# A new order for the head of a two-tile convolution and diffusion kernel

## The chip, the cores and the metric

The kernel runs on one core of one Trainium2 chip. The metric is the device time of one launch in microseconds; less is better. The engines are called PE (matmul), DVE (vector), ACT (scalar), POOL and SP (which issues most DMAs). Each runs its own queue of instructions strictly in order, and they meet only at semaphores.

## The reference

The input x is (8, 32, 32, 64) in float32. Two blocks are added to it one after the other:

```python
x = x + L0(_gn(x))      # group norm over 32 groups of 2 channels, then the diffusion block
x = x + L1(_gn(x))      # group norm, then a ternary 3x3 convolution, relu(y + b)

def L0(h):              # h0 = s0 = h
    g  = relu(bn(dwconv(h, wg)));  g1 = relu(bn(dwconv(h, wg1)))
    gy, gx = sobel(h)
    Dx, Dy = 1/(gy*gy/4 + 1), 1/(gx*gx/4 + 1)
    E = (0.5*(roll(g,1,2) - roll(g,-1,2)) + 0.5*(roll(g1,1,3) - roll(g1,-1,3))) * DT
    ...                 # from g, g1, Dx, Dy: seven coefficient fields
    for _ in range(5):  # h from h, the state before it, and four neighbours
        h, h0 = D*(c0*h0 - 2*E*h + cm_x*roll(h,1,2) + cp_x*roll(h,-1,2)
                   + cm_y*roll(h,1,3) + cp_y*roll(h,-1,3)) + D*(2*DT)*s0, h
    return relu(bn(h))
# L1 needs of its weights: t = 0.7*mean(|W|), the sign of each weight beyond t,
# and alpha = sum(|kept|) / count(kept)
```

## The kernel before, in words

The batch is cut into two tiles of four images (t = 0, 1), each 128 partitions by 2048 elements. The change touches only the head: everything from the load of x to the first diffusion step of tile 0 (step(0, 0)).

The head of a tile consists of these pieces, with the line of the profile in which each appears.

- Group norm: `sum_x` (DVE, L596) sums x, PE adds the sums over partitions (job mean_t), `centre` (DVE, L606) subtracts the mean, `square_of` (ACT) squares, `sum_squares` (DVE, L611) sums, PE adds (job var_t), `scale_s` (DVE) asks ACT for a first inverse root (`rsqrt_first`), refines it with four small operations (L579 to L582), frees the PSUM slot of var_t and scales (L621). Almost every ACT operation has the line L310, so the tiles tell them apart.
- `split_hi` and `split_lo` (L625) cut the normalised tile into a high and a low part, hi_s and lo_s. For tile 0 DVE makes both, for tile 1 ACT makes the high part. PE's `sobel` (L967) multiplies both parts with difference matrices: jobs gy_t_0, gy_t_1, gx_t_0, gx_t_1, a half tile each. ACT squares them out of PSUM (`sobel_square`, coef<-psum 128x1024).
- `reorder` (ACT, ring<-state) lays the tile out for the depthwise convolution; PE transposes it (`to_depthwise`, L938, jobs t2_t_0 and t2_t_1, eight blocks each); ACT takes it out (state<-psum 128x1024). The taps are scaled in place by ACT (`scale_taps`, two operations for each of 16 groups, coef<-coef,scales). PE's `depthwise` (L986, L992) makes a quarter of the result per job, cv_t_0 to cv_t_3; ACT takes it out with a relu (`to_natural`, two operations on 128x512).
- The ternary weights: ACT takes |W| with its sum (job wsum adds it over partitions), `ternary` (DVE) makes the threshold, the count and sum of what is kept, and the ternary weights; PE's job alpha adds count and sum over partitions; DVE forms alpha from it (L864, L865).
- Coefficients: `denominator` and, after ACT's `reciprocal_first` (Ln, then Exp), `newton` and `diffusivities` (DVE, L562 and L703). ACT's `d_of` follows. `divergence`, `over_channels`, `scaled_g` and `source` (DVE, L710 to L758 with L562 between) need all four quarters cv_t_q out of PSUM; `plus_columns`, `minus_columns` and `first_source` follow, the last of them waiting for job gx_1_1.

In step(0, 0) DVE makes five products (`multiply`, L783) into a ring of three buffers, and PE (L1032) first adds `first_two`, then each product. The fourth product waits until PE has added the first.

Every PE job has a number and one of four PSUM slots. `job_table` lists the jobs in the order of PE's queue. A job waits until whoever reads the job before it in the same slot has let it go:

```python
def take(name):
    if uses_before[name]:
        pe.wait_ge(slot_free[slot_of[name]], uses_before[name])
```

Three waits matter beside this one: `to_natural(1, q)` waits for job gx_1_1, `depthwise(t, q)` for the taps of its quarter, and ACT's `reciprocal_first(1)` for job cv_1_3. On ACT, `d_of(0)` stands ahead of `to_natural(0, 2)` and `to_natural(0, 3)`, and waits for the last operation of `diffusivities(0)` (L703, 2048 elements).

Of the kernel before, what the change touches and what calls it, by code (L numbers as in the profile page):

```python
# [14 lines left out]
B, H, W, C = 8, 32, 32, 64  # L15
# [27 lines left out]
def job_table():  # L43

    early = ["mean_0", "var_0", "mean_1", "gy_0_0", "gy_0_1", "t2_0_0", "t2_0_1", "gx_0_0", "var_1", "gx_0_1",
             "cv_0_0", "wsum", "cv_0_1", "cv_0_2", "t2_1_0", "t2_1_1", "cv_0_3"]
    jobs = [(name, i % SLOTS) for i, name in enumerate(early)]

    jobs += [("cv_1_0", 1), ("cv_1_1", 2), ("alpha", 3), ("gy_1_0", 0), ("gy_1_1", 3), ("gx_1_0", 0), ("gx_1_1", 3),
             ("cv_1_2", 1), ("cv_1_3", 2)]

    def halves(name, t):
        return [(f"{name}_{t}_{h}", 2 * t + h) for h in range(2)]  # L60

    for i, (k, t) in enumerate(ORDER):
        if i == 1:
            jobs += [("dv_1_0", 2)] + halves("nat_0", 0) + [("dv_1_1", 3)]
        elif i and ORDER[i - 1][0] < STEPS - 1:
            jobs += halves(f"nat_{ORDER[i - 1][0]}", ORDER[i - 1][1])
        if (k, t) == (STEPS - 2, 1):
            jobs += halves("tx", 0)
        if (k, t) == (STEPS - 1, 1):
            jobs += [("mean2_0", 0), ("var2_0", 1), ("tx_1_0", 0), ("tx_1_1", 1)]  # L70
        jobs += halves(f"acc_{k}", t)
    jobs += [("cf_0_0", 2), ("mean2_1", 0), ("var2_1", 1), ("cf_0_1", 3), ("tb_0_0", 0)]

    quarter_slot = (2, 3, 0, 1)
    for name in ("cf_1_0", "cf_1_1", "tb_0_1", "cf_1_2", "tb_1_0", "cf_1_3", "tb_1_1", "tb_1_2", "tb_1_3"):
        jobs.append((name, 1 if name == "tb_0_1" else quarter_slot[int(name[-1])]))
    return jobs


def network(nc, x, wide_taps, norms, matrices, out_cols, conv_w, out):  # L80
# [11 lines left out]
    with ExitStack() as ctx:  # L92
# [71 lines left out]
        def half(ap, h):  # L164
            return ap[:, h * HALF:(h + 1) * HALF]
# [134 lines left out]
        def _(act):  # L300
# [8 lines left out]
            def copy(dst, src, func=ACT.Copy, **kw):  # L309
                return nc.scalar.activation(dst, src, func, **kw)  # L310

            def rsqrt_first(p, n):

                asked[0] += 1
                act.wait_ge(rs_asked, asked[0])
                then(copy(rs_ln[0:p, 0:n], rs_in[0:p, 0:n], ACT.Ln))
                copy(rs_y[0:p, 0:n], rs_ln[0:p, 0:n], ACT.Exp, scale=-0.5).then_inc(rs_given, 1)

            def square_of(t):
                act.wait_ge(xm_ready, t + 1)  # L320
                copy(wc(square), h_at(t, 0), ACT.Square).then_inc(sq_ready, 1)
# [14 lines left out]
            def reorder(t):  # L336

                act.wait_ge(s_ready, t + 1)
                copy(s_grouped[t].rearrange("p (g a w) -> p g a w", a=CP, w=W),
                     h_at(t, 0).rearrange("p w (a g) -> p g a w", g=CG)).then_inc(s_reordered, 1)  # L340

            def to_depthwise(t, h):

                name = f"t2_{t}_{h}"
                wait_job(act, name)
                groups = slice(h * (CG // 2), (h + 1) * (CG // 2))
                frees(copy(sT[t][:, groups, BT:BT + 128], slot_ap(name).rearrange("p (g r) -> p g r", r=128)), name)

            def scale_taps(groups):

                act.wait_ge(scales_ready, 1)
                for cg in groups:
                    act.wait_ge(taps_in[cg // 4], 16)
                    for conv in range(2):
                        taps = taps_m[:, cg, :, conv, :]
                        copy(taps, taps, ACT.Identity, scale=scales[:, conv, cg:cg + 1]).then_inc(taps_ready, 1)

            def sobel_square(t, g, h):

# [42 lines left out]
            rsqrt_first(128, GROUPS)  # L402
            scale_taps(range(0, 4))
            reorder(0)
            square_of(1)
            scale_taps(range(4, 6))
            sobel_square(0, 0, 0)
            sobel_square(0, 0, 1)
            rsqrt_first(128, GROUPS)
            to_depthwise(0, 0)  # L410
            to_depthwise(0, 1)
            scale_taps(range(6, 8))
            sobel_square(0, 1, 0)
            split_hi(1)
            sobel_square(0, 1, 1)
            act.wait_ge(wl_in, 32)
            copy(wabs, wl, ACT.Abs, accum_out=wred[:, 0:1]).then_inc(wabs_ready, 1)
            scale_taps(range(8, 12))
            reciprocal_first(0)
            scale_taps(range(12, 16))  # L420
            to_natural(0, 0)
            to_natural(0, 1)
            reorder(1)
            wrap(0, 0, s_halo)
            d_of(0)
            to_natural(0, 2)
            to_depthwise(1, 0)
            to_depthwise(1, 1)
            to_natural(0, 3)
            wrap(1, 0, s_halo)  # L430
            act.wait_ge(tern_ready, 1)
            act.wait_ge(zero_ready, 2)
# [106 lines left out]
        def _(dve):  # L539
# [48 lines left out]
            def grouped(ap):  # L588
                return ap.rearrange("p w (g c) -> p w g c", c=2)

            def sum_x(t):

                for h in range(2 - t):
                    dve.wait_ge((x_loaded[t], x_loaded0b)[h], 16)
                    src = half(x_in[0], h) if t == 0 else x_in[1]
                    V.tensor_reduce(gsum[:, t, (0, 4)[h], :], src.rearrange("p (w g c) -> p g w c", g=GROUPS, c=2),  # L596
                                    AX.XY, ALU.add).then_inc(xsum_ready, 1)

            def mean_of(t):
                wait_job(dve, f"mean_{t}")  # L600
# [10 lines left out]
                signal(V.tensor_reduce(gsum[:, t, 2, :], square.rearrange("p (w g c) -> p g w c", g=GROUPS, c=2),  # L611
                                       AX.XY, ALU.add), vsum_ready, t + 1)

            def scale_s(t):
                wait_job(dve, f"var_{t}")
                ask = V.tensor_scalar(rs_in[:, 0:GROUPS], slot_ap(f"var_{t}")[:, 0:GROUPS], 1.0 / PER_GROUP, GN1_EPS,
                                      ALU.mult, ALU.add)
                rsqrt(128, GROUPS, gsum[:, t, 3, :], ask)
                s = grouped(h_at(t, 0))
                leave(f"var_{t}")  # L620
                signal(V.tensor_tensor(s, s, over_w(gsum[:, t, 3, :]), ALU.mult), s_ready, t + 1)  # L621

            def split_lo(t):
# [4 lines left out]
            dve.wait_ge(bn_in, 16)  # L628
            gamma, beta, mean, var = (bn[:, i, :] for i in range(4))
            ask_rsqrt(V.tensor_scalar(rs_in[:, :], var, BN_EPS, None, ALU.add))  # L630
            sum_x(0)
            rsqrt(128, NORMS, var)
            then(V.tensor_tensor(gamma, gamma, var, ALU.mult))
            V.tensor_scalar(scales[:, :, :].rearrange("p v g -> p (v g)"), gamma[:, 0:2 * CG], DT, None, ALU.mult)\
# [8 lines left out]
            signal(V.tensor_copy(shift_hi[32:33, :], shift[32:33, :]), shift_hi_ready, 1)  # L643
            V.tensor_tensor(shift_rows[32:33, :], shift[32:33, :], shift_hi[32:33, :].bitcast(f32), ALU.subtract)\
                .then_inc(shift_ready, 1)
            sum_x(1)
            sum_squares(0)
            scale_s(0)
            signal(V.tensor_copy(wc(s_parts[0][:, :]), h_at(0, 0)), s_hi, 1)
            split_lo(0)  # L650
            mean_of(1)
            centre(1)
            sum_squares(1)
            scale_s(1)
            split_lo(1)

            def ternary():

# [210 lines left out]
            divergence(0)
            channels_made = over_channels(0)  # L870
            g_made = scaled_g(0)
            channels_made()
            g_made()
            source(0)
            columns_made = plus_columns(0)
            dve.wait_ge(outp_in, 16 * 10)
            ask_rsqrt(V.tensor_scalar(rs_in[:, 0:1], outp[:, 3:4], BN_EPS, None, ALU.add))
# [44 lines left out]
        def _(pe):  # L922
# [185 lines left out]
                turns(f"tb_{t}_{i}", [src[:, j * 128:j * 128 + 128] for j in range(16 // out_parts[t])])  # L1108

            pe.wait_ge(mats_in, 16)  # L1110
            pe.wait_ge(xsum_ready, 2)
            mm(take("mean_0")[:, 0:GROUPS], blockm, gsum[:, 0, 0, :], start=True, stop=False)
            mm(slot_ap("mean_0")[:, 0:GROUPS], blockm, gsum[:, 0, 4, :], start=False, stop=True).then_inc(pe_job, 1)
            pe.wait_ge(vsum_ready, 1)
            small("var_0", GROUPS, blockm, gsum[:, 0, 2, :])
            pe.wait_ge(xsum_ready, 3)
            small("mean_1", GROUPS, blockm, gsum[:, 1, 0, :])
            pe.wait_ge(sobel_m_ready, 4)
            sobel(0, 0, 0)
            sobel(0, 0, 1)  # L1120
            to_depthwise(0, 0)
            to_depthwise(0, 1)
            sobel(0, 1, 0)
            pe.wait_ge(vsum_ready, 2)
            small("var_1", GROUPS, blockm, gsum[:, 1, 2, :])
            sobel(0, 1, 1)
            depthwise(0, 0)
            pe.wait_ge(ones_ready, 1)
# [1 line left out]
            small("wsum", 1, ones[:, :], wred[:, 0:1])  # L1130
            depthwise(0, 1)
            depthwise(0, 2)
            to_depthwise(1, 0)
            to_depthwise(1, 1)
            depthwise(0, 3)
            depthwise(1, 0)
            depthwise(1, 1)
            pe.wait_ge(kept_ready, 1)
            small("alpha", 2, ones[:, :], wred[:, 3:5])
            for g in range(2):  # L1140
                for h in range(2):
                    sobel(1, g, h)
# [106 lines left out]
```

## Time and profile before

| | |
|---|---|
| median of three runs | 342.58 us (341.49 to 476.98) |
| profiled execution, device time | 342.63 us |
| its span in the profile | 340.8 us |
| PE busy | 263.7 us, 77% |
| DVE busy | 270.2 us, 79% |
| ACT busy | 137.7 us, 40% |
| POOL busy | 2.8 us, 1% |

The span runs from the first to the last recorded instruction; 1.8 us of the execution's time lie outside it. Busy shares are averages over the whole span, in which the head (the first 121 us) and the steps behind it have different limits.

### The profile page before, as it was taken

The page shows a single profiled execution, that of the slowest core. Times are in us where ns is not written, and L with a number is a line of the kernel's source. Part 1 is how long each engine was busy: PE and PEld are TensorE (multiplying, and loading weights), DVE is VectorE, ACT ScalarE, POOL GpSimd, SP SyncE. Part 2 cuts the span into 40 slices and gives each one's busy share as a digit, 9 for nine tenths or more (in the row PEclk, how much of TensorE's full clock was granted, in tenths as well). Part 3 has the DMA queues.
Part 4 walks back from the last instruction along what each step waited for, and adds up shares of the span by engine and source line. Part 5 has one row for each costly group of instructions (what it writes and reads, how often), then busy time and mean ns, then how long its engine had stood idle before and what let it go on. Part 6 is the DMA issues. An engine that isn't in the chain of part 4 may idle for free. (4 is left out here: it accounts for less than half of the span.)

```text
span 340.8 us, 4181 instructions
## 1 busy us (share of the span) xinstructions
PE 263.7 (77%) x1754; PEld 235.0 (69%) x1754; DVE 270.2 (79%) x223; ACT 137.7 (40%) x198; POOL 2.8 (1%) x20
## 2 busy tenths in 40 slices
PE   0115899599979389999208999999999987768794
PEld 0114788488868377668108899999999976656583
DVE  1987259920399999939999999989999999997911
ACT  3248599984055142060203133242251040452843
POOL 1000000000000000000000000000000000000000
PEclk9999979969999989999757999999999999999899
DMA  7696000000000000000000000000030003000033
GB/s 255 160 430 260 0 2 2 0 0 2 0 0 2 0 0 2 0 0 2 0 0 0 2 0 2 2 0 2 0 125 4 0 0 125 2 0 0 0 125 123
DMA packets 4450, 13.87 MB, mean 41 GB/s; under 512 B 2256, under 2 KB 2256, under 8 KB 3536
## 3 DMA queue, kind: packets, MB, share of 16 engines
q1 hardware_dynamic: 4144, 12.88, 10.3%
q10 hardware_dynamic: 288, 0.72, 0.7%
q8 instruction: 14, 0.23, 0.3%
q14 instruction: 4, 0.03, 0.0%
HBM read 11.50 MB, written 2.10 MB: 40 GB/s over the span
## 5 line engine op out<-in xcount | busy, mean ns | idle before, releaser
L783 DVE TENSOR_TENSOR ring<-coef,state 128x2048 f32<-128x2048 f32 x56 | 124.4, 2286 | 9.2 <-ACT state L310 5.1
L1032 PE MATMUL psum<-mats,ring 128*128 128x128 f32 x896 | 102.9, 274 | 9.9 <-DVE ring L783 9.8
L1032 PEld LDWEIGHTS psum<-mats,ring 128*128 128x128 f32 x896 | 97.8, 141 | 13.5 <-DVE ring L783 13.4
L310 ACT ACTIVATE state<-psum 128x1024 f32<-128x1024 f32 x36 | 34.9, 1024 | 96.2 <-PE psum L1032 68.1
L992 PE MATMUL psum<-coef,state 128*128 128x256 f32 x192 | 45.4, 387 | 0.0
L992 PEld LDWEIGHTS psum<-coef,state 128*128 128x128 f32 x192 | 37.7, 196 | 5.4
L562 DVE SCALAR_TENSOR_TENSOR coef<-coef 128x2048 f32<-128x2048 f32 x15 | 34.4, 2290 | 0.5
L1032 PE MATMUL psum<-mats,first_two 128*128 128x128 f32 x64 | 11.0, 345 | 21.5 <-DVE first_two L562 21.5
L310 ACT ACTIVATE coef<-psum 128x512 f32<-128x512 f32 (+1 forms) x22 | 17.1, 785 | 26.2 <-PE psum L967 15.7
L967 PE MATMUL psum<-hi_s,sobel_m 128*128 128x512 f32 (+2 forms) x48 | 19.5, 412 | 9.4 <-DVE lo_s L625 7.5
L1032 PEld LDWEIGHTS psum<-mats,first_two 128*128 128x128 f32 x64 | 10.1, 185 | 22.1 <-issue 22.1
L1100 PE MATMUL psum<-hi,dense_m 128*128 128x512 f32 x48 | 20.3, 424 | 0.5 <-DVE lo L832 0.5
L1100 PE MATMUL psum<-lo,dense_m 128*128 128x512 f32 x48 | 19.8, 413 | 0.0
L967 PE MATMUL psum<-lo_s,sobel_m 128*128 128x512 f32 (+2 forms) x48 | 18.6, 410 | 0.0
L967 PEld LDWEIGHTS psum<-hi_s,sobel_m 128*128 128x128 f32 x48 | 10.4, 216 | 11.4 <-issue 9.6
L310 ACT ACTIVATE coef<-coef 128x2048 f32<-128x2048 f32 (+1 forms) x8 | 13.8, 1754 | 9.7 <-DVE coef L703 9.6
L310 ACT ACTIVATE coef<-coef,scales 128x384 f32<-128x384 f32 x32 | 16.7, 606 | 0.0
L864 DVE RECIPROCAL wred<-psum 128x1 f32<-128x1 f32 x1 | 0.2, 169 | 20.3 <-PE psum L932 20.3
L938 PE MATMUL psum<-mats,state 128*128 128x128 f32 x128 | 15.6, 276 | 0.3 <-ACT state L310 0.3
L938 PEld LDWEIGHTS psum<-mats,state 128*128 128x128 f32 x128 | 14.6, 144 | 0.6 <-ACT state L310 0.5
L310 ACT ACTIVATE ring<-state 128x2048 f32<-128x2048 f32 x4 | 12.0, 3009 | 7.0 <-DVE state L606 7.0
L837 DVE TENSOR_TENSOR coef<-coef 128x512 f32<-128x512 f32 (+1 forms) x6 | 5.2, 868 | 9.9 <-ACT coef L310 9.8
(121 smaller groups left out, 283.5 us busy)
## 6 DMA issues: line engine op xcount, KB each, us to landing
coef<-in_wide_taps SPq DMA_DIRECT2D x4, 1536.0 KB, 11.4
coef<-in_x SPq DMA_DIRECT2D x2, 1024.0 KB, 5.0
ring<-in_x SPq DMA_DIRECT2D x2, 512.0 KB, 6.7
ring<-in_x SPq DMA_DIRECT2D x1, 1024.0 KB, 9.8
out<-coef SPq DMA_DIRECT2D x2, 512.0 KB, 3.1
out<-coef SPq DMA_DIRECT2D x4, 256.0 KB, 2.9
mats<-in_matrices ACTq DMA_DIRECT2D x1, 384.0 KB, 6.6
bn<-in_norms ACTq DMA_DIRECT2D x1, 320.0 KB, 3.1
```

The costliest lines, as they stand in the source:

```text
L310: return nc.scalar.activation(dst, src, func, **kw)
L562: return V.scalar_tensor_tensor(out=out_ap, in0=in0, scalar=scalar, in1=in1, op0=op0, op1=op1)
L783: V.tensor_tensor(wc(ring[:, slot, :]), wc(coef[:, t, a, :]), h_at(t, k, dw, dc), ALU.mult)\
L837: V.tensor_tensor(part(coef[:, t, 3, :], t, h), part(coef[:, t, 0, :], t, h), part(coef[:, t, 2, :], t, h), ALU.add).then_inc(sum_ready, 1)
L864: then(V.reciprocal(wred[:, 5:6], slot_ap("alpha")[:, 1:2]))
L938: ins = nc.tensor.transpose(dst[:, j * 128:j * 128 + 128], src, ident)
L967: ins = mm(dst[:, bank * BANK + to * C:bank * BANK + (to + count) * C], sobel_m[:, m, :], part[:, frm * C:(frm + count) * C], start=(i == ...
L992: ins = mm(to, sT[t][:, cg, dy * BT:dy * BT + 128], taps_m[:, cg, dy, :, :].rearrange("p v n -> p (v n)"), start=False, stop=(dy == 2), sk ...
L1032: ins = mm(slot_ap(name)[:, (j % 8) * 128:(j % 8) * 128 + 128], src[:, j * 128:j * 128 + 128], ident, is_transpose=True, start=first and j ...
L1100: ins = mm(to, dense_m[:, b, dy, :], rows[:, j0 + b:j0 + b + 4, dy * BT:dy * BT + 128], start=(n == 0), stop=(n == len(steps) - 1))
```

## The change

1. PSUM slots and the order of the jobs are written out. Job var_1 moves ahead of t2_0_0, cv_0_3 and alpha move ahead of t2_1_0. Alpha's slot is now 0, between cv_0_2 and gy_1_0; before it was 3.
2. x of tile 1 is summed in two halves. The first follows the squares' sum of tile 0 where it stood ahead of it; the second is made while ACT works on the inverse root of tile 0.
3. ACT's order: square_of(1) moves behind the first of the Sobel squares, scale_taps(6, 8) and split_hi(1) behind all four of tile 0, rsqrt_first for tile 1 behind to_depthwise(0, *), reorder(1) ahead of to_natural(0, 0), to_natural(0, 3) ahead of to_depthwise(1, *).
4. `reorder` walks both operands in the order w, a, g: the read is contiguous in runs of 64, the write goes in steps of 128 elements, where before the write was contiguous and the read went in steps of 66.
5. DVE's order: split_lo(1) behind `ternary`; the wait for job alpha and its two small operations behind `source(0)`, where they stood ahead of `divergence(0)`.

```diff
-    early = ["mean_0", "var_0", "mean_1", "gy_0_0", "gy_0_1", "t2_0_0", "t2_0_1", "gx_0_0", "var_1", "gx_0_1",
-             "cv_0_0", "wsum", "cv_0_1", "cv_0_2", "t2_1_0", "t2_1_1", "cv_0_3"]
-    jobs = [(name, i % SLOTS) for i, name in enumerate(early)]
-
-    jobs += [("cv_1_0", 1), ("cv_1_1", 2), ("alpha", 3), ("gy_1_0", 0), ("gy_1_1", 3), ("gx_1_0", 0), ("gx_1_1", 3),
-             ("cv_1_2", 1), ("cv_1_3", 2)]
+    early = [("mean_0", 0), ("var_0", 1), ("mean_1", 2), ("gy_0_0", 3), ("gy_0_1", 0), ("var_1", 1), ("t2_0_0", 2),
+             ("t2_0_1", 3), ("gx_0_0", 0), ("gx_0_1", 1), ("cv_0_0", 2), ("wsum", 3), ("cv_0_1", 3), ("cv_0_2", 0),
+             ("cv_0_3", 1), ("alpha", 0), ("t2_1_0", 2), ("t2_1_1", 3), ("cv_1_0", 1), ("cv_1_1", 2), ("gy_1_0", 0),
+             ("gy_1_1", 3), ("gx_1_0", 0), ("gx_1_1", 3), ("cv_1_2", 1), ("cv_1_3", 2)]
+    jobs = list(early)
...
-                copy(s_grouped[t].rearrange("p (g a w) -> p g a w", a=CP, w=W),
-                     h_at(t, 0).rearrange("p w (a g) -> p g a w", g=CG)).then_inc(s_reordered, 1)
+                copy(s_grouped[t].rearrange("p (g a w) -> p w a g", a=CP, w=W),
+                     h_at(t, 0).rearrange("p w (a g) -> p w a g", g=CG)).then_inc(s_reordered, 1)
...
             reorder(0)
-            square_of(1)
             scale_taps(range(4, 6))
             sobel_square(0, 0, 0)
+            square_of(1)
             sobel_square(0, 0, 1)
-            rsqrt_first(128, GROUPS)
             to_depthwise(0, 0)
             to_depthwise(0, 1)
+            rsqrt_first(128, GROUPS)
+            sobel_square(0, 1, 0)
+            sobel_square(0, 1, 1)
             scale_taps(range(6, 8))
-            sobel_square(0, 1, 0)
-            split_hi(1)
-            sobel_square(0, 1, 1)
             act.wait_ge(wl_in, 32)
             copy(wabs, wl, ACT.Abs, accum_out=wred[:, 0:1]).then_inc(wabs_ready, 1)
+            split_hi(1)
             scale_taps(range(8, 12))
             reciprocal_first(0)
             scale_taps(range(12, 16))
+            reorder(1)
             to_natural(0, 0)
             to_natural(0, 1)
-            reorder(1)
             wrap(0, 0, s_halo)
             d_of(0)
             to_natural(0, 2)
+            to_natural(0, 3)
             to_depthwise(1, 0)
             to_depthwise(1, 1)
-            to_natural(0, 3)
...
-            sum_x(1)
             sum_squares(0)
-            scale_s(0)
+            sum_x(1, 0)
+            scale_s(0, lambda: sum_x(1, 1))
...
             scale_s(1)
-            split_lo(1)
...
             denominator(0)
             ternary()
+            split_lo(1)
             newton(0)
             diffusivities(0)
 
+            divergence(0)
+            channels_made = over_channels(0)
+            g_made = scaled_g(0)
+            channels_made()
+            g_made()
+            source(0)
             wait_job(dve, "alpha")
             then(V.reciprocal(wred[:, 5:6], slot_ap("alpha")[:, 1:2]))
             ins = V.tensor_tensor(wred[:, 7:8], slot_ap("alpha")[:, 0:1], wred[:, 5:6], ALU.mult)
             ins.then_inc(alpha_ready, 1)
             dve.wait_ge(alpha_ready, 1)
             leave("alpha")
-            divergence(0)
-            channels_made = over_channels(0)
-            g_made = scaled_g(0)
-            channels_made()
-            g_made()
-            source(0)
...
             sobel(0, 0, 0)
             sobel(0, 0, 1)
+            pe.wait_ge(vsum_ready, 2)
+            small("var_1", GROUPS, blockm, gsum[:, 1, 2, :])
             to_depthwise(0, 0)
             to_depthwise(0, 1)
             sobel(0, 1, 0)
-            pe.wait_ge(vsum_ready, 2)
-            small("var_1", GROUPS, blockm, gsum[:, 1, 2, :])
             sobel(0, 1, 1)
...
             depthwise(0, 2)
+            depthwise(0, 3)
+            pe.wait_ge(kept_ready, 1)
+            small("alpha", 2, ones[:, :], wred[:, 3:5])
             to_depthwise(1, 0)
             to_depthwise(1, 1)
-            depthwise(0, 3)
             depthwise(1, 0)
             depthwise(1, 1)
-            pe.wait_ge(kept_ready, 1)
-            small("alpha", 2, ones[:, :], wred[:, 3:5])
             for g in range(2):
                 for h in range(2):
                     sobel(1, g, h)
```

## Rows read from the trace of the kernel before

**Rows 1.** Waits of DVE, 50 to 135 us: line, releaser, total, times, longest.

```profile
DVE wred L864 <- PE psum L932: 20.3, 1, 20.3
```

**Rows 2.** Timeline of PE, 60 to 123 us: start, length, instructions [idle before <-releaser].

```profile
68.66 3.67 PE L938 MATMUL psum<-mats,ring 128*128 128x128 f32 x16 [4.57 <-ACT ring L310]
...
90.37 0.48 PE L967 MATMUL psum<-hi_s,sobel_m 128*128 128x512 f32 x1
...
100.20 0.28 PE L967 MATMUL psum<-lo_s,sobel_m 128*128 128x64 f32 x1
102.66 0.45 PE L986 MATMUL psum<-shift_rows,ones_r 128*128 128x512 f32 x1 [2.18 <-ACT first_two L310]
...
119.31 3.47 PE L1032 MATMUL psum<-mats,first_two 128*128 128x128 f32 x16 [5.18 <-DVE first_two L562]
```

**Rows 3.** Timeline of DVE, 58 to 142 us.

```profile
58.74 9.27 DVE L562 SCALAR_TENSOR_TENSOR coef<-coef 128x2048 f32<-128x2048 f32 x4
68.05 2.29 DVE L703 TENSOR_TENSOR coef<-coef 128x2048 f32<-128x2048 f32 x1
...
91.19 2.16 DVE L710 TENSOR_TENSOR coef<-coef 128x1920 f32<-128x1920 f32 x1
...
112.28 2.28 DVE L758 TENSOR_TENSOR coef<-coef 128x2048 f32<-128x2048 f32 x1
...
121.40 11.10 DVE L783 TENSOR_TENSOR ring<-coef,state 128x2048 f32<-128x2048 f32 x5
132.41 9.26 DVE L562 SCALAR_TENSOR_TENSOR coef<-coef 128x2048 f32<-128x2048 f32 x4
```

**Rows 4.** Timeline of DVE, 8 to 26 us.

```profile
8.73 1.22 DVE L596 TENSOR_REDUCE gsum<-ring 128x32 f32<-128x1024 f32 x1 [0.49 <-DMA ring<-in_x]
...
18.21 2.28 DVE L611 TENSOR_REDUCE gsum<-ring 128x32 f32<-128x2048 f32 x1
...
22.10 0.19 DVE L579 TENSOR_TENSOR rs_t<-rs_y 128x32 f32<-128x32 f32 x1 [0.63 <-ACT rs_y L310]
...
23.00 2.29 DVE L621 TENSOR_TENSOR state<-state,gsum 128x2048 f32<-128x2048 f32 x1
```

**Rows 5.** Timeline of PE, 34 to 44 us.

```profile
34.02 0.39 PE L967 MATMUL psum<-lo_s,sobel_m 128*128 128x512 f32 x1
...
43.17 0.47 PE L967 MATMUL psum<-hi_s,sobel_m 128*128 128x512 f32 x1 [1.88 <-ACT state L310]
```

**Rows 6.** Timeline of ACT, 14 to 75 us.

```profile
14.22 1.91 ACT L310 ACTIVATE ring<-state 128x2048 f32<-128x2048 f32 x1 [5.51 <-DVE state L606]
...
42.02 1.92 ACT L310 ACTIVATE state<-psum 128x1024 f32<-128x1024 f32 x2
...
46.76 1.91 ACT L310 ACTIVATE hi_s<-state 128x2048 fp32r<-128x2048 f32 x1
...
50.13 4.16 ACT L310 ACTIVATE coef<-coef,scales 128x384 f32<-128x384 f32 x8
54.69 2.00 ACT L310 ACTIVATE coef<-coef,minus 128x2048 f32<-128x2048 f32 x1 [0.40 <-DVE coef L562]
56.72 1.91 ACT L310 ACTIVATE coef<-coef 128x2048 f32<-128x2048 f32 x1
...
62.59 0.57 ACT L310 ACTIVATE coef<-psum 128x512 f32<-128x512 f32 x1
...
64.50 4.11 ACT L310 ACTIVATE ring<-state 128x2048 f32<-128x2048 f32 x1
...
70.37 3.71 ACT L310 ACTIVATE coef<-coef 128x2048 f32<-128x2048 f32 x2 [1.16 <-DVE coef L703]
```

**Rows 7.** Two stretches: length, busy time of each engine, PEclk (granted share of full clock), DMA.

```profile
44.00:47.40 3.40, 3.40 (x11) 2.84 (x10) 1.41 (x1) 3.40 (x6) 0.00 (x0) 0.50 0.02 5
68.70:74.70 6.00, 6.00 (x23) 5.46 (x24) 1.64 (x1) 4.84 (x8) 0.00 (x0) 0.50 0.00 0
```

More of the change, by code:

```diff
@@ L589, in grouped, with sum_x @@
                 return ap.rearrange("p w (g c) -> p w g c", c=2)
[L591 to L597, printed above, removed]
+            def sum_x(t, h):
+                dve.wait_ge(x_loaded[t] if t or h == 0 else x_loaded0b, 16)
+                V.tensor_reduce(gsum[:, t, (0, 4)[h], :], half(x_in[t], h).rearrange("p (w g c) -> p g w c", g=GROUPS, c=2),
+                                AX.XY, ALU.add).then_inc(xsum_ready, 1)
             def mean_of(t):
@@ L612, in sum_squares, with scale_s @@
                                        AX.XY, ALU.add), vsum_ready, t + 1)
-            def scale_s(t):
+            def scale_s(t, meanwhile=lambda: None):
                 wait_job(dve, f"var_{t}")
-                ask = V.tensor_scalar(rs_in[:, 0:GROUPS], slot_ap(f"var_{t}")[:, 0:GROUPS], 1.0 / PER_GROUP, GN1_EPS,
-                                      ALU.mult, ALU.add)
-                rsqrt(128, GROUPS, gsum[:, t, 3, :], ask)
+                ask_rsqrt(V.tensor_scalar(rs_in[:, 0:GROUPS], slot_ap(f"var_{t}")[:, 0:GROUPS], 1.0 / PER_GROUP, GN1_EPS,
+                                          ALU.mult, ALU.add))
+                meanwhile()
+                rsqrt(128, GROUPS, gsum[:, t, 3, :])
                 s = grouped(h_at(t, 0))
@@ L630, in _ @@
             ask_rsqrt(V.tensor_scalar(rs_in[:, :], var, BN_EPS, None, ALU.add))
-            sum_x(0)
+            sum_x(0, 0)
+            sum_x(0, 1)
             rsqrt(128, NORMS, var)
@@ L1110, in _, with group_mean @@
             pe.wait_ge(mats_in, 16)
-            pe.wait_ge(xsum_ready, 2)
-            mm(take("mean_0")[:, 0:GROUPS], blockm, gsum[:, 0, 0, :], start=True, stop=False)
-            mm(slot_ap("mean_0")[:, 0:GROUPS], blockm, gsum[:, 0, 4, :], start=False, stop=True).then_inc(pe_job, 1)
+            def group_mean(t):
+                pe.wait_ge(xsum_ready, 2 * t + 2)
+                mm(take(f"mean_{t}")[:, 0:GROUPS], blockm, gsum[:, t, 0, :], start=True, stop=False)
+                mm(slot_ap(f"mean_{t}")[:, 0:GROUPS], blockm, gsum[:, t, 4, :], start=False, stop=True).then_inc(pe_job, 1)
+            group_mean(0)
             pe.wait_ge(vsum_ready, 1)
             small("var_0", GROUPS, blockm, gsum[:, 0, 2, :])
-            pe.wait_ge(xsum_ready, 3)
-            small("mean_1", GROUPS, blockm, gsum[:, 1, 0, :])
+            group_mean(1)
             pe.wait_ge(sobel_m_ready, 4)
```

## The prediction

> **What bounds the kernel now.** I read the waits first. In the head one row stands out: DVE stands still for 20.3 us until job alpha is done [rows 1]. The busy shares say DVE is the fullest engine, yet here it does nothing. The DVE timeline shows what is queued behind that wait: the whole chain from `divergence(0)` at 91.19 to the first step at 121.40 and `newton(1)` at 132.41, with no gap [rows 3]. What DVE needs for `divergence(0)` itself is only the last quarter of tile 0, which ACT has out of PSUM long before. The PE timeline then shows why alpha is late (it is queued behind tile 1's first two quarters, done just before 90.37) and what else hangs on PE: tile 1's four Sobel jobs (90.37 to 100.5), then cv_1_2 and cv_1_3 from 102.66, and then 5.18 us of idleness until the first step's source comes at 119.31 [rows 2]. So DVE is late by its order, and PE has slack of about 5 us at the end of the head. Behind 132.41 the work is not touched; I follow the change until `newton(1)` starts and carry the difference on.
>
> **Tile 0's statistics (gain 1.0).** Before, 2.2 us of sum stood ahead of `sum_squares(0)`, which started at 18.21. ACT's square ends at 16.13 [rows 6]; now the sum starts there, ends at 18.4, and PE's answer is there 0.8 later (20.49 to 21.28, where the small operation that asks ACT starts, 0.82 before the row at 22.10) [rows 4]. The first half of x's sum, 1.22, lies in those 0.8 and sticks out by 0.4; the second, 1.22, lies over ACT's inverse root, which before was a wait of 0.63, and sticks out by 0.6. Then the four small ones, 0.90 [rows 4]: 18.45 + 1.22 + 0.25 + 1.22 + 0.90 = 22.0, against 23.00. Everything up to the Sobel jobs shifts by 1.0. gy_0_0 ended at 34.4 [rows 5], now 33.4; gy_0_1, 14 matmuls of the 48 that take 10.1 in [rows 2], ends at 36.4.
>
> **Tile 1's statistics (loss).** The new place of square_of(1) is behind a Sobel square that waits for gy_0_0. ACT has the squares at 33.4 + 0.95 + 1.9 = 36.25, and DVE's sum of them, 2.3, ends at 38.55. PE has var_1 ahead of the transposes now, so behind that wait stand t2_0_0, t2_0_1, gx_0_0, gx_0_1 and all of depthwise: PE idles from 36.4 to 38.55, where before it ran on. Then 0.5 for var_1, 1.9 for the transposes: 40.95. ACT waits for them in order (its last copy ends at 42.0, 0.96 each [rows 6]) and only then gives the inverse root, 0.5, DVE refines, 0.90, and lets the slot go at 43.5. gx_0_1 has that slot: 43.5 + 2.1 (10 matmuls) = 45.7.
>
> From gx_0_1 on ACT is the limit. One Sobel square, split_hi and |W| take 3.37 together (46.76 to 50.13), four groups' half of 4.16 is 2.05, eight operations 4.1, Ln and Exp 3.95 (54.69 to 58.63) [rows 6]. `reciprocal_first(0)` ends at 45.7 + 3.4 + 2.05 + 4.1 + 3.95 = 59.2, where it ended at 58.63. DVE's `denominator`, `ternary` (wsum follows cv_0_0, about 51.7, plus 4) and the moved split_lo(1), 2.3, end at 58.0 and hide below it; should they not, each us over 59.2 counts fully.
>
> The clock makes this later. A PE stop of 1.88 us at 43.17 was followed by 3.4 us at a granted 0.50, which is 1.2 GHz, the lower level [rows 5, 7]. The new stop of 2.1 us has the same length. Sixteen transposes took 3.67 there, a block 0.23 against 0.12 at full level (10 matmuls of the Sobel kind scale alike), so I charge 0.48 of the low stretch: 1.6 us. The ends are 0 and 2.9 (6.0 us low as after 68.70 [rows 7]); I take 1.6 because the stop is like the shorter one's. Inverse root and its copies follow: Exp ends at **60.8**.
>
> **When tile 0's coefficients can start.** From Exp's end it was 0.1 + 9.3 + 2.3 = 11.7 to the end of L703 [rows 3]: 72.5. Then `d_of(0)`, 3.65, two quarters of 0.955 each (62.59 to 64.50 is two) [rows 6] and 0.1: **T = 78.1**, and `divergence(0)` starts, 13 us before 91.19. The reorder's new form has no row: no operation of ACT here only writes in large steps. Below lies 1.91, a contiguous copy, above 4.11, as now [rows 6], and I would take the upper. It costs nothing either way: behind Exp, 4.1 of taps, the reorder, 1.9 and 0.75 must fit into the 11.7 that DVE needs, which holds up to 4.9. The moved taps hide too (the last are ready at 65, when cv_0_2 ends at about 65).
>
> **Where the 13 us go.** Alpha now sits in slot 0, behind cv_0_2, which ACT reads only behind `d_of(0)`, and ahead of gy_1_0. So PE stops with cv_0_3 done (about 71) until 77.1. That alone is harmless: transposes at the low level, 3.7, and two quarters of 5.6 (four banks from 102.66 to 113.9 are two quarters) with 1 us more for the clock end at 93.4. But gy_1_0 needs alpha's slot, and DVE lets it go only behind `source(0)`: 21.1 us from `divergence(0)` (91.19 to 112.28) [rows 3] and 0.5 for the small ones, T + 21.65 = 99.75. PE stands for 6.4 us with all of tile 1's remainder behind it: four Sobels 10.1, then the wait of 2.2 for ACT, two quarters 11.25 [rows 2]. After stops of 4.57 and 5.18 PE ran at the low level, for 6.0 us in the first case [rows 7], and the source's 16 transposes at 119.31 took 3.47 against 1.8 [rows 2]. I charge the Sobels 2.0, between 0 and 2.9. gx_1_1 ends at G = 99.75 + 10.1 + 2.0 = **111.85**, before at 100.5.
>
> The Trainium skill, page TensorE: Matmul & The Clock Gate, section What's actually happening, says that the throttled state is the default and activity releases it. By that rule each of the three new stops is paid for again in clock; without it G would be 108.3 and the kernel 2.7 us faster than before, which is the first rival. The rows above speak for the rule.
>
> DVE reaches `first_source` at about T + 26.4 = 104.5 and waits for gx_1_1 there. Then `denominator(1)` waits for ACT's shifted copy, G + 4.0 (100.5 to 104.45 before), and takes 2.3: the first product starts at G + 6.35 = 118.2, 3.2 before 121.40. Even this is lost: PE ends cv_1_3 only at G + 13.4, adds the source, 1.8, and the first product, 1.75, at G + 16.95. The fourth product waits for that and ends at G + 19.25, the fifth at G + 21.5. **`newton(1)` starts at 133.35**, against 132.41 [rows 3]: 0.9 later. PE's idle 5.18 at the end of the head is gone; that was the slack in which the loss had to fit. reciprocal_first(1), behind cv_1_3, ends at G + 18.4 and stays hidden.
>
> **Sum.** The profiled execution took 342.63 (span 340.8 and 1.8 outside), 0.05 over the median of the runs. 342.63 + 0.9 = 343.5.
>
> **Rivals.** (1) *The clock holds.* If neither the stop before var_1 nor that before gy_1_0 drops the clock, T is 76.5, G 108.25, newton(1) 129.75: 342.63 - 2.7 = 339.9. Against it: every stop of over 1.8 us in the head before a resumption was followed by a low stretch, except the 2.18 at 102.66 [rows 2]. (2) *Slower, by clock:* the level stays low all through the Sobels. 10.1 becomes 19, the ends of tile 1's quarters follow, and newton(1) starts 7 us later than forecast: 350.5. It decides from a low stretch of over 6.0, the longest that a row shows with PE at work [rows 7]. A milder form, with 2.9 for each charge, gives T 79.4, G 114.05, newton(1) 135.55 and 345.8. (3) *Alpha's slot doesn't hold PE*, because DVE's reading or PE's order lies otherwise than I read it. Then gx_1_1 ends at 93.4 + 10.1 = 103.5, cv_1_3 at 116.9, the first product is added at 120.5 and newton(1) starts at 125: 335.2, faster by over 2%. Only the code speaks against it, but plainly. (4) *The change does not do what it says*, L710 staying near 91: for that another wait would have to end last there, and the only one left, for the last quarter, ended before 81. I give it no chance of its own.
>
> **How the numbers follow.** Forecast with its clock cases between 341.5 and 345.8: 0.66. Rival 1, 338.5 to 341.5: 0.18. Rival 3: 0.07. Rival 2 in full: 0.04; small errors of the sum in queue order upward, to 348: 0.05. The range runs from 338.5 to 346.5. Two per cent is 6.9 us, about what a measurement of this kernel can tell from no change; only rival 3 passes it downwards (below 335.7), only rival 2 upwards: 0.06 faster, 0.89 within, 0.05 slower.
>
> **What would show it.** Right: L710 starts near 78 instead of 91.19; the first PE L967 of tile 1 starts near 99.7 with some 6 us of idleness released by DVE's small write, at PEclk 0.5; DVE idles before first_source (7 us) and within the ring; PE idles some 2 us before var_1. newton(1) within 2 us of 133. Wrong: gy_1_0 right behind cv_1_1 (rival 3); L710 later than 81, which would mean that reciprocal_first(0) or the reorder lies on the path.

## The result and the profile after

The changed kernel takes 345.12 us (median of four, 344.47 to 345.73), the kernel before 342.08 us (median of four) in the same comparison. One of these four executions of the kernel before was slow, at 476.98 us; the ratio leaves it out and goes by the median of the other three, 341.58. It is 1.0104, with a 95% interval of 1.008 to 1.0127. So the changed kernel is 1% slower (3.5 us), a difference that is measured clearly and is within 2%. The forecast was 343.5, with 338.5 to 346.5 as the range. The profiled execution of the changed kernel took 345.73 us; its span is 343.9, 3.1 above the 340.8 of before.

The waits of the changed kernel in the first 140 us show what came in the place of DVE's one wait of 20.3 [rows 1]: columns as there.

```profile
DVE first_two L561 <- PE psum L966: 8.4, 1, 8.4
PE psum L966 <- DVE wred L565: 7.1, 1, 7.1
PE psum L931 <- ACT ring L309: 6.6, 1, 6.6
DVE gsum L608 <- ACT ring L309: 6.5, 2, 6.3
DVE coef L708 <- ACT ring L309: 5.8, 1, 5.8
DVE ring L781 <- PE psum L1031: 5.7, 1, 5.7
```

DVE now waits in four shorter pieces (5.8, 8.4, 1.7 and 5.7 us) that sum to 21.7, and PE has two stops that it did not have, 6.6 ahead of alpha and 7.1 ahead of gy_1_0. The piece of 1.7 is in the timeline below, at 116.43. L565 is the small write with which DVE lets a slot go, here alpha's.

The timeline of DVE in the changed kernel, 36 to 140 us, answers to [rows 3]:

```profile
36.77 2.29 DVE L608 TENSOR_REDUCE gsum<-ring 128x32 f32<-128x2048 f32 x1 [6.33 <-ACT ring L309]
...
43.49 0.19 DVE L578 TENSOR_TENSOR rs_t<-rs_y 128x32 f32<-128x32 f32 x1 [3.67 <-ACT rs_y L309]
...
60.43 9.27 DVE L561 SCALAR_TENSOR_TENSOR coef<-coef 128x2048 f32<-128x2048 f32 x4 [1.34 <-ACT coef L309]
...
77.85 2.16 DVE L708 TENSOR_TENSOR coef<-coef 128x1920 f32<-128x1920 f32 x1 [5.82 <-ACT ring L309]
...
98.93 0.16 DVE L869 RECIPROCAL wred<-psum 128x1 f32<-128x1 f32 x1
...
112.43 2.29 DVE L561 SCALAR_TENSOR_TENSOR first_two<-coef,state 128x2048 f32<-128x2048 f32 x1 [8.42 <-PE psum L966]
116.43 2.29 DVE L561 SCALAR_TENSOR_TENSOR coef<-coef 128x2048 f32<-128x2048 f32 x1 [1.71 <-ACT coef L309]
118.76 6.70 DVE L781 TENSOR_TENSOR ring<-coef,state 128x2048 f32<-128x2048 f32 x3
131.19 4.49 DVE L781 TENSOR_TENSOR ring<-coef,state 128x2048 f32<-128x2048 f32 x2 [5.73 <-PE psum L1031]
135.60 9.26 DVE L561 SCALAR_TENSOR_TENSOR coef<-coef 128x2048 f32<-128x2048 f32 x4
```

`divergence(0)` (its first line is L708 here) starts at 77.85, 13.3 us before the 91.19 of before. The first product (L781) starts at 118.76, only 2.6 before 121.40, and `newton(1)` at 135.60, 3.2 after 132.41 [rows 3]. So 13.3 us are won, and 16.5 are lost again between the two rows.

PE's timeline of the changed kernel, 39 to 130 us, answers to [rows 2] and shows where:

```profile
39.11 0.41 PE L931 MATMUL psum<-gsum,mats 128*128 128x32 f32 x2 [2.35 <-DVE gsum L608]
...
76.89 0.56 PE L931 MATMUL psum<-wred,ones 128*128 128x2 f32 x2 [6.58 <-ACT ring L309]
...
99.56 0.76 PE L966 MATMUL psum<-hi_s,sobel_m 128*128 128x512 f32 x1 [7.07 <-DVE wred L565]
...
112.05 0.28 PE L966 MATMUL psum<-lo_s,sobel_m 128*128 128x64 f32 x1
114.51 0.45 PE L985 MATMUL psum<-shift_rows,ones_r 128*128 128x512 f32 x1 [2.18 <-ACT first_two L309]
114.80 4.44 PE L991 MATMUL psum<-coef,state 128*128 128x256 f32 x12
...
119.29 2.75 PE L991 MATMUL psum<-coef,state 128*128 128x256 f32 x12
...
127.49 1.91 PE L1031 MATMUL psum<-mats,first_two 128*128 128x128 f32 x16
```

Tile 1's Sobels start at 99.56 (before 90.37) and end at 112.3 (before 100.5). The wait of 2.18 behind them is the same as before. But the twelve matmuls after it take 4.44 us where the next twelve take 2.75. The source comes straight behind cv_1_3 at 127.49; the idle 5.18 of [rows 2] is gone.

The clock in three stretches of the changed kernel, columns as in [rows 7]:

```profile
92.60:99.50 6.90, 0.00 (x0) 0.00 (x0) 6.72 (x7) 0.00 (x0) 0.00 (x0) 0.68 0.00 0
99.60:112.30 12.70, 12.70 (x48) 10.48 (x48) 4.37 (x3) 3.08 (x3) 0.00 (x0) 0.77 0.00 0
114.50:118.80 4.30, 4.29 (x14) 3.45 (x14) 2.56 (x3) 2.77 (x3) 0.00 (x0) 0.63 0.02 4
```

PE does nothing in the first, and the granted clock falls in it: it is 1.00 until 95 and 0.50, which is 1.2 GHz, from 96 on (a row below). In the second, 48 matmuls take 12.7 us instead of 10.1; the granted clock is 0.50 until 105.2 and 0.99 from there. In the third it is low again, from about 115.5 on.

### The profile page after: what moved, and what is told of

Same layout as the page of the kernel before. It is cut to its first block and busy times, and to the rows that moved or that the text cites. A ratio compares the mean times of both kernels' runs of the same rounds, so it can differ in the third digit from the quotient of the medians.

```text
span 343.9 us, 4185 instructions
## 1 busy us (share of the span) xinstructions
PE 266.0 (77%) x1756; PEld 237.3 (69%) x1756; DVE 270.5 (79%) x224; ACT 137.4 (40%) x198; POOL 2.8 (1%) x20
## 5 line engine op out<-in xcount | busy, mean ns | idle before, releaser
L781 DVE TENSOR_TENSOR ring<-coef,state 128x2048 f32<-128x2048 f32 x56 | 124.5, 2287 | 14.9 <-PE psum L1031 9.6
L1031 PE MATMUL psum<-mats,ring 128*128 128x128 f32 x896 | 101.7, 273 | 7.7 <-DVE ring L781 7.5
L966 PE MATMUL psum<-hi_s,sobel_m 128*128 128x512 f32 (+2 forms) x48 | 21.6, 454 | 12.8 <-DVE wred L565 7.1
L966 PEld LDWEIGHTS psum<-hi_s,sobel_m 128*128 128x128 f32 x48 | 11.8, 246 | 15.5 <-issue 13.3
L1031 PE MATMUL psum<-mats,first_two 128*128 128x128 f32 x64 | 9.4, 311 | 16.4 <-DVE first_two L561 16.4
L1099 PE MATMUL psum<-hi,dense_m 128*128 128x512 f32 x48 | 20.3, 424 | 0.5 <-DVE lo L830 0.5
L966 PE MATMUL psum<-lo_s,sobel_m 128*128 128x512 f32 (+2 forms) x48 | 20.3, 444 | 0.0
L1031 PEld LDWEIGHTS psum<-mats,first_two 128*128 128x128 f32 x64 | 8.7, 164 | 16.7 <-issue 16.6
L966 PEld LDWEIGHTS psum<-lo_s,sobel_m 128*128 128x128 f32 x48 | 11.7, 243 | 2.1
```

Of the source, the lines that this page charges most:

```text
L781: V.tensor_tensor(wc(ring[:, slot, :]), wc(coef[:, t, a, :]), h_at(t, k, dw, dc), ALU.mult)\
L966: ins = mm(dst[:, bank * BANK + to * C:bank * BANK + (to + count) * C], sobel_m[:, m, :], part[:, frm * C:(frm + count) * C], start=(i == ...
L1031: ins = mm(slot_ap(name)[:, (j % 8) * 128:(j % 8) * 128 + 128], src[:, j * 128:j * 128 + 128], ident, is_transpose=True, start=first and j ...
L1099: ins = mm(to, dense_m[:, b, dy, :], rows[:, j0 + b:j0 + b + 4, dy * BT:dy * BT + 128], start=(n == 0), stop=(n == len(steps) - 1))
```

## The experiments

The theory that stands behind the forecast has two parts. **Slot:** DVE's early start is worth nothing, because alpha's slot, let go only behind `source(0)`, holds PE and with it tile 1. **Clock:** each stop of PE is paid for again at 1.2 GHz. The rivals are that tile 1's later statistics are the whole loss, and that the bound of the head was DVE's wait itself. Ratios are to the kernel before, run on the same chip with each group (median 341.39 for the first four, 340.82 for the last four). The changed kernel was measured only in the first comparison, so its 345.12 is set against medians from other chips; where it matters, the difference of the two ratios is given too. The start of `newton(1)` in the profiled executions is the more direct measure of what a change in the head does.

**1. The slot is let go early.** The changed kernel, with alpha read ahead of `divergence(0)`:

```diff
+            wait_job(dve, "alpha")      # and the two operations, and leave("alpha")
             divergence(0)
...
             source(0)
-            wait_job(dve, "alpha")      # and the two operations, and leave("alpha")
```

> The changed kernel with one thing undone: DVE reads alpha and lets its slot go ahead of divergence(0), as before the change. Slot theory (PE stands because alpha's slot is let go only behind source(0)): the stop of 7.07 us ahead of gy_1_0 goes, tile 1's Sobels start near 92.5 instead of 99.56 and keep the full clock, gx_1_1 ends near 102.6 instead of 112.3, newton(1) starts at 124 to 126 instead of 135.6: 333.5 to 336 us, faster than before the change by about 2%. Rival (the loss of 3 us is the later statistics of tile 1, and the slot only moves idleness about): newton(1) stays near 135 and the time near 345.

Measured: 335.62 us, ratio 0.9822 (0.9782 to 0.9862). The rows are from DVE's timeline at 78 us and at 121, and from PE's:

```profile
78.17 0.17 DVE L863 RECIPROCAL wred<-psum 128x1 f32<-128x1 f32 x1 [5.52 <-PE psum L931]
...
78.74 2.16 DVE L708 TENSOR_TENSOR coef<-coef 128x1920 f32<-128x1920 f32 x1
...
121.00 4.49 DVE L781 TENSOR_TENSOR ring<-coef,state 128x2048 f32<-128x2048 f32 x2 [4.05 <-PE psum L1031]
125.41 9.26 DVE L561 SCALAR_TENSOR_TENSOR coef<-coef 128x2048 f32<-128x2048 f32 x4
```

```profile
106.01 0.45 PE L985 MATMUL psum<-shift_rows,ones_r 128*128 128x512 f32 x1 [2.18 <-ACT first_two L309]
106.30 2.75 PE L991 MATMUL psum<-coef,state 128*128 128x256 f32 x12
```

`divergence(0)` starts even 0.9 later than in the changed kernel, and `newton(1)` 10.2 earlier, at 125.41. The four Sobels end 2.18 before 106.01, at 103.8, 8.5 earlier than in the changed kernel, and cv_1_2 ran at full clock. So the place of three tiny operations is worth 9.5 us of the median (9.6 by the two ratios), and tile 1's statistics, unchanged here, are not the main loss. This kernel is also close to what the third rival of the prediction described, a slot that does not hold PE: its sum had the Sobels end at 103.5, `newton(1)` at 125 and the time at 335.2. The end of the Sobels was expected at 102.6; it came 1.2 later, 0.6 of it because this profiled execution was already that much later in Exp, and most of the rest because cv_1_0 ran longer at the low level (3.72 us instead of 2.89).

**2. The stop stays, the clock is held.** The changed kernel, with 28 matmuls whose results nobody reads:

```diff
             depthwise(1, 1)
+            pe.wait_ge(s_lo, 2)
+            for i in range(28):
+                mm(psum[:, 0, BANK:2 * BANK], sobel_m[:, 0, :], s_parts[0][:, 0:BANK], start=True, stop=True, ...)
             for g in range(2):
```

> The changed kernel, and PE fills its stop ahead of gy_1_0 with 28 extra matmuls (512 columns each, 0.233 us at full clock, 6.5 us) into the unused second bank of alpha's slot; nobody reads them. The wait for the slot stays as it is. Clock theory (the stop is paid for twice, the second time because PE resumes at 1.2 GHz): the four Sobel jobs take 10.1 us instead of 12.7, and the low stretch in cv_1_2 behind them may go too: newton(1) 2.6 to 4.4 us earlier, 340.7 to 342.5 us. Rival (the level does not follow PE's stops): same time as the changed kernel, 345.1, or later if 28 matmuls run into the wait's end.

Measured: 340.94 us, ratio 0.9997 (0.9971 to 1.0023), 4.2 us below the changed kernel's median (3.7 by the two ratios). The three stretches that answer to those above (the stop, the Sobels, cv_1_2):

```profile
92.60:99.50 6.90, 6.10 (x27) 4.58 (x25) 6.72 (x7) 0.00 (x0) 0.00 (x0) 1.00 0.00 0
99.60:109.70 10.10, 10.10 (x48) 8.42 (x48) 4.41 (x3) 3.08 (x3) 0.00 (x0) 1.00 0.00 0
111.90:115.60 3.70, 3.70 (x17) 3.29 (x18) 1.99 (x2) 2.75 (x3) 0.00 (x0) 1.00 0.02 4
```

gy_1_0 starts at 99.59, as in the changed kernel (99.56), so the wait is untouched. The 48 matmuls take 10.1 us instead of 12.7, and the low stretch behind the 2.18 wait is gone as well; `newton(1)` starts at 131.29, 4.3 earlier. With its clock held from this stop on, the changed kernel is equal to the one before. So the clock behind the stop is worth as much as the whole measured loss; the time that PE stands (7.1 us) is what ate the gain. This reading rests on the one execution that has a profile (339.76 us). The ten range from 339.38 to 342.79, so it is not shown that both low stretches are gone in each of them.

**3. Tile 1's square in its old place.**

```diff
             scale_taps(range(4, 6))
+            square_of(1)
             sobel_square(0, 0, 0)
-            square_of(1)
```

> The changed kernel with square_of(1) ahead of the first Sobel square instead of behind it; the rest as changed. If the place of tile 1's square sets the start of tile 0's coefficients, as the prediction has it: PE does not stop for var_1 (2.35 us before), gx_0_1 ends 3.5 us earlier, Exp ends near 56.8 instead of 60.3, divergence(0) starts near 74.4 instead of 77.85, and as everything behind it is rigid, newton(1) starts at 132.1 and the time is 341.6 us, equal to before the change. Rival (the early part has slack, only the slot matters): below 1 us of gain.

Measured: 342.04 us, ratio 1.0015 (0.9993 to 1.0037), 3.1 us below the changed kernel. From DVE's timeline:

```profile
32.59 2.29 DVE L608 TENSOR_REDUCE gsum<-ring 128x32 f32<-128x2048 f32 x1 [2.06 <-ACT ring L309]
...
40.08 0.19 DVE L578 TENSOR_TENSOR rs_t<-rs_y 128x32 f32<-128x32 f32 x1 [3.06 <-ACT rs_y L309]
...
56.94 9.27 DVE L561 SCALAR_TENSOR_TENSOR coef<-coef 128x2048 f32<-128x2048 f32 x4 [1.33 <-ACT coef L309]
...
131.91 9.27 DVE L561 SCALAR_TENSOR_TENSOR coef<-coef 128x2048 f32<-128x2048 f32 x4
```

The sum comes 4.2 earlier, `newton(0)` 3.5, `newton(1)` 3.7 (131.91 against 135.60). PE had no stop before var_1, and its clock was 1.00 all through 36.6 to 43.6. The early part has no slack: what ACT's order loses at 34 us arrives at 135. So this loss, too, is as large as the net loss of the change; slot (10.2 us at `newton(1)` in experiment 1), clock (4.3) and square (3.7) overlap in part, and the slot is the largest.

**4. DVE's move alone, in the kernel before.**

```diff
-            wait_job(dve, "alpha")      # and the two operations, and leave("alpha")
             divergence(0)
...
             source(0)
+            wait_job(dve, "alpha")      # and the two operations, and leave("alpha")
```

> The kernel before with only DVE's part of the change: alpha is read behind source(0). DVE gets rid of its wait of 20.3 us and starts divergence(0) near 80.4 instead of 91.2. Slot theory: alpha is in slot 3 here, and gy_1_1 needs it, so PE stops behind gy_1_0 from 93.3 until 101.9; with 2.4 us of low clock gx_1_1 ends near 111.5 and newton(1) starts at 133 to 135.2 instead of 132.4: 342.7 to 345 us. Rival (the 20.3 us wait of DVE was the bound of the head): newton(1) starts some 8 to 11 us earlier, 331 to 334 us.

Measured: 344.74 us, ratio 1.0074 (1.0042 to 1.0106). DVE's and PE's timelines:

```profile
79.92 2.16 DVE L710 TENSOR_TENSOR coef<-coef 128x1920 f32<-128x1920 f32 x1 [8.76 <-ACT ring L310]
```

```profile
101.63 0.77 PE L967 MATMUL psum<-hi_s,sobel_m 128*128 128x512 f32 x1 [8.57 <-DVE wred L566]
...
113.70 4.44 PE L992 MATMUL psum<-coef,state 128*128 128x256 f32 x12
```

DVE starts 11.3 us earlier, and the kernel is slower; `newton(1)` is at 134.50, within the expected 133 to 135.2. The stop is now ahead of gy_1_1, whose slot 3 alpha has here: another slot, the same mechanism. The ten runs fall into two groups: seven at 344.35 to 345.43 with a mean granted clock of 0.935, and three at 342.08 to 342.25 with 0.945. In the profiled execution, one of the seven, cv_1_2 again takes 4.44. The medians of the groups lie 2.9 us apart. The profiled one has two low stretches that are missing in other kernels' profiles: this one, 1.7 us by the difference of 4.44 and 2.75, and one near the end, 1.6 us (see *Behind `newton(1)`* below). Together they could be the 2.9; since the three have no profile of their own, this stays an inference.

**5. Alpha off both critical places.** The changed kernel:

```diff
-             ("t2_0_1", 3), ... ("cv_0_1", 3), ("cv_0_2", 0), ("cv_0_3", 1), ("alpha", 0), ("t2_1_0", 2), ...
+             ("t2_0_1", 3), ... ("cv_0_1", 3), ("alpha", 1), ("cv_0_2", 0), ("cv_0_3", 1), ("t2_1_0", 2), ...
...
             split_lo(1)
+            wait_job(dve, "alpha")      # and the two operations, and leave("alpha")
             newton(0)
...
             depthwise(0, 1)
+            pe.wait_ge(kept_ready, 1)
+            small("alpha", 2, ones[:, :], wred[:, 3:5])
             depthwise(0, 2)
             depthwise(0, 3)
-            pe.wait_ge(kept_ready, 1)
-            small("alpha", 2, ones[:, :], wred[:, 3:5])
```

> The changed kernel with alpha taken off both queues' critical places: its job behind cv_0_1 in slot 1, its reading behind split_lo(1), where DVE waited 1.34 us for Exp anyway. PE's stop ahead of alpha (6.6 us at 70.3) moves: the transposes of tile 1 run at 70, and PE then waits for ACT until about 78.7 before cv_1_0 (two us earlier than 80.6), at low clock at first. Slot theory: gx_1_1 near 101.5, newton(1) at 123 (earlier reading alone gave 125.4), 332 to 334 us. Rival (only the late release costs, the job's own place is free): as with the early reading alone, 335.6.

Measured: 334.05 us, ratio 0.9781 (0.9746 to 0.9817). It is 1.6 us below the first experiment's median, just above the 332 to 334 that was expected. The intervals of the two ratios overlap, so this small difference rests on the profiles: `newton(1)` is at 123.99 against 125.41. PE's timeline shows why it isn't more:

```profile
70.38 1.91 PE L937 MATMUL psum<-mats,ring 128*128 128x128 f32 x16
78.95 0.77 PE L985 MATMUL psum<-shift_rows,ones_r 128*128 128x512 f32 x1 [6.66 <-ACT state L309]
79.51 4.59 PE L991 MATMUL psum<-coef,state 128*128 128x256 f32 x12
```

The stop of 6.6 has only changed its place: now PE waits for ACT, which takes the transposed halves out behind `d_of(0)`, and pays for it with 1.8 us of clock in cv_1_0.

**6. Both corrections.** Experiments 5 and 3 together.

> As the early alpha job, and square_of(1) ahead of the first Sobel square. If the two losses are separate links of one chain, they add: newton(1) another 3.7 us earlier, near 119.3, and 328 to 330.5 us. Rival (with PE's stop gone the early part has slack): as with the early alpha job alone.

Measured: 331.99 us, ratio 0.9719 (0.967 to 0.9767). Again below the previous one, but by 2.1 us and not by 3.7, and above the expected 328 to 330.5. DVE's `divergence(0)` came 3.7 earlier (74.20 against 77.92), `newton(1)` only 1.6 (122.36 against 123.99). The difference is clock, in PE's timeline:

```profile
75.79 5.15 PE L991 MATMUL psum<-coef,state 128*128 128x256 f32 x12
...
101.97 4.03 PE L991 MATMUL psum<-coef,state 128*128 128x256 f32 x12
```

cv_1_0 is a little slower than in experiment 5, and the stretch behind the 2.18 wait is at the low level here (4.03), where in experiment 5 it was not. Together the two cost 1.8 us more than in experiment 5; the expectation had nothing for them.

**7. PSUM emptied before `d_of(0)`.** Experiment 6, and:

```diff
-            d_of(0)
             to_natural(0, 2)
             to_natural(0, 3)
             to_depthwise(1, 0)
             to_depthwise(1, 1)
+            d_of(0)
```

> As both together, and ACT takes the last two quarters of tile 0 and tile 1's transposed halves out of PSUM before d_of(0) instead of behind it. divergence(0) can start when L701 ends, near 69, but its second part waits for d_of(0), near 74.4; cv_1_0 starts near 70 instead of 75. The DVE chain is then the longer one: newton(1) near 113.3, 322 to 326 us. Rival (d_of's place is free, since DVE needs it as much as the quarters): within 1 us of both together.

Measured: 324.46 us (323.09 to 324.75), ratio 0.9493 (0.9454 to 0.9532). DVE's and PE's timelines:

```profile
68.64 2.16 DVE L708 TENSOR_TENSOR coef<-coef 128x1920 f32<-128x1920 f32 x1 [0.69 <-ACT ring L309]
...
74.03 2.23 DVE L712 TENSOR_TENSOR coef<-ring 128x1984 f32<-128x1984 f32 x1 [2.96 <-ACT coef L309]
```

```profile
69.67 0.45 PE L985 MATMUL psum<-shift_rows,ones_r 128*128 128x512 f32 x1 [1.52 <-ACT state L309]
```

The waits of 5.82 on DVE and 6.66 on PE are 0.69 and 1.52. DVE pays 2.96 for `d_of(0)` in the middle of `divergence(0)`, as expected. `newton(1)` starts at 114.27, 21.3 us before the changed kernel. This beats both kernels by 5% and more.

**8. The kernel before with alpha early, and nothing else.** Its job behind cv_0_1 in slot 3, its reading ahead of `newton(0)`.

> The kernel before with one thing changed: alpha's job behind cv_0_1 (slot 3), read ahead of newton(0). Nothing of the change is in it. Slot theory: DVE starts divergence(0) at 80.4 instead of 91.2 and PE does not stop; PE's end of the head then sets newton(1), near 121.7 instead of 132.4: 330.5 to 332.5 us. That would be below the changed kernel with the early alpha job, so that the rest of the change is worth nothing without square_of(1)'s old place. Rival (the new order of statistics, taps and reorder is what makes the gain possible): above 335.

Measured: 329.97 us, ratio 0.9674 (0.9632 to 0.9716). DVE's timeline:

```profile
110.00 11.31 DVE L784 TENSOR_TENSOR ring<-coef,state 128x2048 f32<-128x2048 f32 x5
121.23 2.29 DVE L563 SCALAR_TENSOR_TENSOR coef<-coef 128x2048 f32<-128x2048 f32 x1
```

As in the kernel before, DVE does not wait inside the first step, and the row at 121.23 is `newton(1)`, 11.2 us earlier than there. This is 4.1 us below experiment 5, which has all of the change with alpha early, and 2.0 below experiment 6. So the rest of the change (statistics, square, taps, reorder, slots) is a loss by itself as it was made. Whether it becomes a gain in experiment 7 is not shown: that one also moves `d_of(0)`, and no run has that move in the kernel of experiment 8.

## Why the prediction was right, and what it missed

- **What bounds the head.** Right. DVE's wait of 20.3 was an effect of its order, and the slack on PE was what could be spent. Experiment 4 shows that taking the wait away alone gives no gain, experiments 1 and 8 that letting alpha go early does.
- **Tile 0's statistics, 1.0.** L619, the scaling, starts at 21.93, forecast 22.0. Right.
- **Tile 1's statistics.** The sum was forecast to end at 38.55; it starts at 36.77 and ends at 39.06. PE's stop was 2.35 (forecast 2.1), and `newton(0)` starts at 60.43, where Exp was put at 60.8. The clock's charge of 1.6 belonged there: 40.0 to 43.7 ran at a granted 0.57. Experiment 3 shows the loss of this part as 3.7 us at `newton(1)`.
- **T.** Forecast 78.1; L708 starts at 77.85. The reorder in its new form takes 3.78 and 3.82 us instead of 4.11 and hid, as said.
- **The slot.** The release was forecast at T + 21.65 = 99.75; gy_1_0 starts at 99.56 after a stop of 7.07. Shown by experiments 1 and 4. Rival 3, a slot that does not hold PE, fell here; experiment 1 shows that its sum was sound for a kernel in which the slot is free.
- **The clock behind the stop.** Charged 2.0; the 48 matmuls took 12.7 instead of 10.1, that is 2.6. gx_1_1 ended at 112.3 against the forecast 111.85. The low stretch ended at 105.2, in the middle of the Sobels, so rival 2 in full fell too. The Trainium skill, page TensorE: Matmul & The Clock Gate, section What's actually happening, says that the throttled state is the default and that activity releases it. For this stop the trace agrees: the granted clock falls to 0.50 while PE stands and is back at 105.2, with PE at work since 99.56. Rival 1, the clock that holds, fell; experiment 2 gives the price of the clock from this stop on, 4.3 us at `newton(1)` and 3.7 to 4.2 in the medians.
- **The term that was mis-sized** is the one behind gx_1_1, "then the wait of 2.2 for ACT, two quarters 11.25". I took the two quarters at full clock because the only row with this stop, at 102.66, was followed by full clock [rows 2]; among the rivals it even stands as the exception among the stops. In the changed kernel the same stop was followed by a low stretch, and the quarters took 12.98 (114.51 to 127.49), 1.7 more. That and 0.45 at gx_1_1 make 2.15 of the 2.25 us between the forecast 133.35 and the measured 135.60. The sum said 0.9 us slower, the spans say 3.1 and the medians 3.5; the mechanism was right, the size was short by this charge.
- **What was luck.** The result lies in the range because the range was wide enough upwards, not because the sum was exact: the forecast was 1.6 under the median and 2.2 under the profiled execution, and "`newton(1)` within 2 us of 133", a sign of being right, failed by 0.6 (135.60). The milder form of rival 2 has 135.55 and 345.8, but by another path (T 79.4 and G 114.05; measured 77.85 and 112.3), so it hit the number only.
- **Behind `newton(1)`** the two kernels' profiled executions agree: it starts 3.2 later and the span is 3.1 longer, 208.4 and 208.3 us from there to the end. In general this part is not rigid, as the prediction took it to be. From the start of `newton(1)` to the end of the span it is 208.2 to 208.4 us in the kernel before, the changed kernel and experiments 4, 5 and 7, and 206.7 to 207.0 in experiments 1, 2, 3, 6 and 8. The 1.6 us are one low stretch behind a PE stop of 1.8 to 1.9 us near the end. The two rows, columns as in [rows 7], show the matmuls behind this stop in the kernel before and in experiment 1:

```profile
320.20:323.60 3.40, 3.40 (x11) 2.71 (x10) 2.89 (x2) 2.36 (x3) 0.00 (x0) 0.53 0.00 0
```

```profile
313.30:316.60 3.30, 3.30 (x17) 2.69 (x16) 2.89 (x2) 2.49 (x4) 0.00 (x0) 1.00 0.00 0
```

The kernel before ranges from 340.42 to 343.12 us in its 25 executions beside the first four experiments; this stretch could be part of that, but these executions have no profile, so it is not shown. So a difference of 1.6 us between two single profiled executions says nothing of the head unless `newton(1)` shows it.

## What to carry to other kernels

A PSUM slot is a wait in both directions: before a reader is moved back on its engine, look up who takes the slot next and what stands behind that on PE. Here `divergence(0)` started 13 us earlier, and three small operations moved past 21 us of work made a kernel that is 1% slower; without that move it is 1.8% faster (experiment 1). Taking away the longest wait of the busiest engine is only worth what the other engines' slack allows; follow the chain to the first instruction behind which nothing changes. And a result that is needed late (alpha, here needed near the end) should be made when its slot is free, and read where its reader waits anyway.

## What the runs showed of the hardware

- The level fell at different moments. In the stop of 7.07 us of the changed kernel it fell while PE stood. At the short stop of 2.18 it was at 1.00 all through the stop and fell only when PE had been at work again for 1 us. Three rows of the changed kernel, columns as in [rows 7]; PE is idle in the first two and at work in the third:

```profile
96.00:97.00 1.00, 0.00 (x0) 0.00 (x0) 0.90 (x2) 0.00 (x0) 0.00 (x0) 0.50 0.00 0
112.30:114.50 2.20, 0.03 (x1) 0.02 (x1) 2.07 (x1) 2.11 (x4) 0.00 (x0) 1.00 0.00 0
116.00:117.00 1.00, 1.00 (x3) 0.73 (x3) 0.57 (x1) 1.00 (x3) 0.00 (x0) 0.50 0.00 0
```

- A stop of the same length may or may not lower the clock. The wait of 2.18 us ahead of cv_1_2 is the same in all kernels of this study. The twelve matmuls behind it took 2.75 us in the kernel before and in experiments 1, 2, 5 and 8, and 4.03 to 4.44 in the changed kernel and in experiments 3, 4, 6 and 7 (4.44, 4.44, 4.03, 4.27). In experiment 7 PE had worked without any stop from 69.67 to 91.0 before it. The stop near the end, 1.84 to 1.89 us, goes both ways too. What decides it, these runs do not show.
- Filling a stop with unused matmuls kept the granted clock at 1.00 through it and through the next one (experiment 2) and won 3.7 to 4.2 us, though nothing else was changed.
- On ACT a copy of 2048 elements per partition from SBUF to SBUF took 1.91 us contiguous, 4.11 with the read in steps of 66 elements, and 3.78 to 3.82 with a contiguous read and the write in steps of 128. So here a large step cost about as much in the write as in the read.
